# Reordering the weight split, the first loads of x and the entry to the router in a fused attention, state-space and router kernel

## The edit

Four pieces. (1) In a splitting turn GpSimd subtracts the low half ahead of the first residual addition instead of behind the copy of values, and SyncE issues the next load ahead of the two stores. (2) Stage B's program on SyncE is written out, and the first two loads of x for stage C stand at its turns 3 and 4 instead of 5 and 6. (3) At the passage from C to D the router's statistics, normalization, transposes, raw product and logits of its first tile stand earlier; the sums of squares of the last tile are formed by 16 products on TensorE instead of two additions on GpSimd and 4 products. The last group and its last turns are written out on VectorE. (4) In a router turn VectorE takes the statistics ahead of the mixed addition, and ScalarE's scaling stands ahead of its copies of raw logits and weights.

```diff
+        def norm_sums_of_tiles(pe, it):
+            pe.wait_ge(c_sq.sem, c_sq.at(it, 1))
+            pe.wait_ge(c_ysc.sem, c_ysc.at(it, 1))
+            for q in range(4):
+                for t in range(4):
+                    mm = pe.matmul(bank[5][:, q:q + 1], y[:, t, q * P:(q + 1) * P], ones[:, 0:1], start=t == 0, stop=t == 3)
+            mm.then_inc(c_norm.sem, 1)
...
# VectorE, a turn of stage C
             add_out(dve, it, u, 1)
+            if tail:
+                d_dve_stats(dve, 0, first=True)
             add_out(dve, it, u, 2)
...
# SyncE, a splitting turn of stage A
+                    load_split(sp, (r - SPLITS - 1) * 2 + par + 1)
                     store_split(sp, (r - SPLITS - 1) * 2 + par)
-                    load_split(sp, (r - SPLITS - 1) * 2 + par + 1)
...
# SyncE, stage B
-                if isinstance(u, int) and TILES - 3 <= u < TILES - 1:
-                    n = u - (TILES - 3)
+                if 3 <= u < 5:
+                    n = u - 3
                     sp.wait_ge(b_st[n].sem, b_st[n].at(0, 16))
                     sp.sem_inc(stand, 1)
                     sp.dma_start(xT[:, n], xt_d[n]).then_inc(c_xt[n].sem, 16)
...
# GpSimd, a turn of stage A
+                if split is not None:
+                    pool_low(pool, split)
                 pool_residual(pool, i, 0)
                 if not late:
                     pool_values(pool, i + 2, par, r + 1)
-                if split is not None:
-                    pool_low(pool, split)
...
# GpSimd, passage
-            pool.wait_ge(c_proj.sem, c_proj.at(G * TILES - 1, CT + GATES))
             pool.memset(d_zero, 0.0).then_inc(d_z.sem, 1)
             pool.wait_ge(d_z.sem, 1)
             d_pool(pool, 0)
-            c_pool_turn(pool, G * TILES, last=True)
+            pool.wait_ge(c_rms.sem, c_rms.at(G * TILES, 1))
+            pool.tensor_tensor(rr, ms, half_neg[:, :], ALU.pow).then_inc(c_r.sem, 1)
             d_pool(pool, 1)
...
# ScalarE, passage and router turn
+            act.wait_ge(c_proj.sem, c_proj.at(G * TILES - 1, CT + GATES))
+            act.sem_inc(stand, 1)
+            d_act_norm(act, 0, 0, first=True)
+            d_act_x(act, 0, first=True)
             square_gated(act, G * TILES, 1)
             square(act, G * TILES)
             y_high(act, G * TILES, 1)
-            d_act_norm(act, 0, 0, first=True)
+            d_act_raw(act, 0, first=True)
             act.preload_act_table_set("exp_and_others")
-            d_act_x(act, 0, first=True)
+            d_act_exp(act, 0)
             d_act_norm(act, 1, 1, first=True)
-            d_act_raw(act, 0, first=True)

             def d_turn(n, par, first=False, late=False, last=False):
-                d_act_exp(act, n)
+                if not first:
+                    d_act_exp(act, n)
                 if not last:
                     d_act_x(act, n + 1)
+                d_act_scaled(act, n, par, first)
+                if not last:
                     d_act_raw(act, n + 1)
                 d_act_w(act, n, first)
-                d_act_scaled(act, n, par, first)
...
# VectorE, passage and router turn
-            dve.wait_ge(c_acc.sem, c_acc.at(G * TILES - 1, 4))
-            d_dve_stats(dve, 0, first=True)
             y_root(dve, G * TILES)
...
             mean_square(dve, G * TILES)
+            dve.wait_ge(d_w.sem, 64)
+            d_dve_logits(dve, 0)
+            row_scale(dve, G * TILES)
             d_dve_stats(dve, 1)
-            row_scale(dve, G * TILES)
-            for q in range(4):
+            add_out(dve, G * TILES, 0, 0)
+            d_dve_choose(dve, 0)
+            for q in range(1, 4):
                 add_out(dve, G * TILES, 0, q)
-            dve.wait_ge(d_w.sem, 64)
-            dve.wait_ge(c_acc.sem, c_acc.at(G * TILES, 4))

             def d_turn(n, par, first=False, late=False, last=False):
-                d_dve_logits(dve, n)
-                d_dve_choose(dve, n)
+                if not first:
+                    d_dve_logits(dve, n)
+                    d_dve_choose(dve, n)
+                if not late:
+                    d_dve_stats(dve, n + 2)
                 if not first:
                     d_dve_mixed(dve, n - 1)
-                if not late:
-                    d_dve_stats(dve, n + 2)
...
# TensorE, passage
-            total_square(pe, G * TILES)
-            norm_sums(pe, G * TILES)
-            out_product(pe, G * TILES, 0)
             d_pe_x(pe, 0, 0, first=True)
-            out_product(pe, G * TILES, 1)
             pe.wait_ge(d_w.sem, 64)
             d_pe_raw(pe, 0)
-            out_product(pe, G * TILES, 2)
+            total_square(pe, G * TILES)
+            norm_sums_of_tiles(pe, G * TILES)
             d_pe_logits(pe, 0, first=True)
-            out_product(pe, G * TILES, 3)
+            for q in range(4):
+                out_product(pe, G * TILES, q)
+            pe.wait_ge(c_acc.sem, c_acc.at(G * TILES, 4))
```

More of the change, by code:

```diff
@@ L1027, in add_out, with c_dve_turn @@
                                      op0=ALU.mult, op1=ALU.add).then_inc(c_acc.sem, 1)
-        def c_dve_turn(dve, g, j, par):
+        def c_dve_turn(dve, g, j, par, tail=False):
             it = g * TILES + j * 2 + par
@@ L1098, in c_dve_turn, with c_pool_turn @@
             add_out(dve, it, u, 3)
-        def c_pool_turn(pool, it, last=False):
-            if not last:
-                pool_low(pool, it + TILES)
+        def c_pool_turn(pool, it):
+            pool_low(pool, it + TILES)
             pool.wait_ge(c_sq.sem, c_sq.at(it, 1))
@@ L1205, in build @@
         d_sx = view(4, DM)
[L1206 to L1211, removed]
         wr = view(KT, E)
@@ L1216, in build @@
         d_z = signal("d_z", 1)
+        d_stats = small[:, 0:24].rearrange("p (q s) -> p q s", q=4)
+        d_mv = small[:, 24:32].rearrange("p (q s) -> p q s", q=4)
+        d_vpe = small[:, 32:36]
+        d_rstd = small[:, 36:40]
+        d_shift = small[:, 40:48].rearrange("p (s q) -> p s q", s=2)
+        d_zero = small[:, 48:52]
         d_w = signal("d_w", 64)
@@ L1457, in _, with b_turn @@
             store_x(sp, 0, 0)
-            def b_turn(u, r, par, first=False, last=False):
-                if isinstance(u, int) and TILES - 3 <= u < TILES - 1:
-                    n = u - (TILES - 3)
+            def b_turn(u, par, first=False, last=False):
+                if 3 <= u < 5:
+                    n = u - 3
                     sp.wait_ge(b_st[n].sem, b_st[n].at(0, 16))
@@ L1474, in b_turn @@
                 load_square(sp, TILES + 1 + u)
-            b_turns(sp, b_turn)
+            for u in range(TILES):
+                b_turn(u, (u + 1) % 2, first=u == 0, last=u == TILES - 1)
             c_sp(sp)
@@ L1681, in _ @@
             dve.wait_ge(c_init.sem, 3)
-            with dve.Fori(0, G) as g:
+            with dve.Fori(0, G - 1) as g:
                 c_dve_group(dve, g)
@@ L1686, in _ @@
                     c_dve_turn(dve, g, j, 1)
+            c_dve_group(dve, G - 1)
+            with dve.Fori(0, 3) as j:
+                c_dve_turn(dve, G - 1, j, 0)
+                c_dve_turn(dve, G - 1, j, 1)
+            c_dve_turn(dve, G - 1, 3, 0)
+            c_dve_turn(dve, G - 1, 3, 1, tail=True)
             y_add(dve, G * TILES, 0)
```

## The program it belongs to

```python
x = x + cross_attention(layernorm(x), ctx, ctx, mask)        # 32 heads of 16
# state-space layer (64 heads of 64, state 128, 8 groups):
proj = layernorm(x) @ in_proj_w.T                           # gate, x, B, C, dt
xBC = silu(causal_conv4(proj_xBC))
dt = softplus(dt + dt_bias); state = state * exp(dt * A) + dt * x * B; y = state . C + x * D
yn = y * rsqrt(mean(y * y per group) + eps) * norm_weight * silu(gate)
x = x + yn @ out_proj_w.T
# router layer:
flat = layernorm(x)
scores = softmax(flat @ router_weight.T + router_bias)      # 64 experts
w = top 8 of scores
x = x + flat * sum(w) + w_dense @ expert_bias
```

## Where the time went without the edit

| | us |
|---|---|
| median of three runs (lowest, highest) | 3418.48 (3416.52, 3418.85) |
| profiled execution | 3417.97, span 3416.0 |
| TensorE busy (matmul) | 3214.4 (94%) |
| VectorE busy | 2745.0 (80%) |
| ScalarE busy | 1931.4 (57%) |
| GpSimd busy | 926.1 (27%) |

### One profiled run, no edit

One profiled execution on the slowest core, in us unless ns is written; L12 is line 12 of the kernel. 1 busy time (PEld: TensorE's weight loads), 2 busy tenths in 40 slices (PEclk: granted clock), 3 DMA queues, 4 the chain that ended last, 5 costly groups with the idle time before them and its releaser, 6 DMA issues. The chain is left out here.

```text
span 3416.0 us, 80018 instructions
## 1 busy us (share of the span) xinstructions
PE 3214.4 (94%) x27964; PEld 1747.9 (51%) x27964; DVE 2745.0 (80%) x4063; ACT 1931.4 (57%) x2938; POOL 926.1 (27%) x685
## 2 busy tenths in 40 slices
PE   7867878999999999999999999999999999999975
PEld 5655654555555555555555555555555555555543
DVE  8976997888888888888888888888888888888876
ACT  7877876555555555555555555555555555555545
POOL 7776841111111111111111111111111111211124
PEclk9988998999999999999999999999999999999988
DMA  2222125322332233224223422242223223322212
GB/s 79 60 62 74 32 93 157 95 84 83 112 94 81 81 116 90 81 81 124 81 81 81 124 81 81 81 124 81 81 82 124 81 81 87 118 81 81 69 34 86
DMA packets 141141, 299.48 MB, mean 88 GB/s; under 512 B 15009, under 2 KB 60705, under 8 KB 131873
## 3 DMA queue, kind: packets, MB, share of 16 engines
q1 hardware_dynamic: 138912, 290.44, 28.9%
q0 software_dynamic: 2176, 8.39, 0.7%
HBM read 247.93 MB, written 50.86 MB: 87 GB/s over the span
## 5 line engine op out<-in xcount | busy, mean ns | idle before, releaser
L786 PE MATMUL bank<-work 128*128 128x512 f16 x7680 | 1713.5, 380 | 0.0
L786 PEld LDWEIGHTS bank<-work 128*128 128x128 f16 x7680 | 736.6, 99 | 860.7 <-issue 2.7
L1043 DVE SCALAR_TENSOR_TENSOR work<-bank,cw,work 128x488 f32<-128x488 f32 (+2 forms) x1152 | 840.7, 730 | 207.4 <-ACT work L926 136.8
L826 PE MATMUL bank<-work 128*128 128x512 f16 x3120 | 707.9, 380 | 0.0
L931 ACT ACTIVATE work<-work 128x512 f32<-128x512 f32 x384 | 241.6, 629 | 736.3 <-DVE work L1043 735.7
L272 POOL TENSOR_TENSOR work<-work 128x896 f16<-128x896 f32 x72 | 165.2, 2294 | 1756.9 <-ACT work L267 1756.9
L926 ACT ACTIVATE work<-bank,cb,cw 128x512 f32<-128x512 f32 x384 | 297.2, 774 | 551.5 <-PE bank L786 551.5
L826 PEld LDWEIGHTS bank<-work 128*128 128x128 f16 x3120 | 305.9, 98 | 326.4 <-issue 3.6
L1056 DVE TENSOR_TENSOR_SCAN work<-work,eye 128x512 f32<-128x512 f32 x256 | 409.9, 1622 | 0.0
L1026 DVE SCALAR_TENSOR_TENSOR acc<-bank,work,acc 128x512 f32 x260 | 194.2, 747 | 221.0 <-PE bank L826 221.0
L405 POOL TENSOR_TENSOR work<-work,small 128x1024 f32<-128x1024 f32 x128 | 242.3, 1897 | 49.7 <-DVE small L394 49.6
(11 more groups left out here) (147 smaller groups left out, 3376.2 us busy)
## 6 DMA issues: line engine op xcount, KB each, us to landing
work<-in_w_all SPq DMA_DIRECT2D x154, 448.0 KB, 4.3
work<-xt SPq DMA_DIRECT2D x64, 1024.0 KB, 4.8
work<-da SPq DMA_DIRECT2D x128, 512.0 KB, 7.0
w_split<-work SPq DMA_DIRECT2D x72, 320.0 KB, 7.1
work<-w_split SPq DMA_DIRECT2D x24, 512.0 KB, 4.2
wo_split<-work SPq DMA_DIRECT2D x72, 128.0 KB, 7.5
acc<-in_x SPq DMA_DIRECT2D x32, 256.0 KB, 3.4
work<-w_split SPq DMA_DIRECT2D x8, 1024.0 KB, 5.8
```

The lines of the kernel that those rows point to most:

```text
L786: mm = pe.matmul(b[:, :], w_g[:, w_part, n, k, :], xT[:, par, x_part, k, :], start=s == 0, stop=s == len(steps) - 1)
L826: mm = pe.matmul(bank[6 + q % 2][:, :], yn[:, y_part, t, q * P:(q + 1) * P], w_o[:, w_part, t, :], start=s == 0, stop=s == len(steps) - 1)
L1043: dve.scalar_tensor_tensor(out=o[:, :, s:], in0=h[:, :, 0:SEQ - s], scalar=cw[:, bass.ds(i, 1), tap], in1=o[:, :, s:], op0=ALU.mult, op1=A ...
```

## A guess before measuring

The prediction took TensorE to bound the long projection loop, unchanged, and summed four gains outside it: 27 + 2 + 7 + 11 = 47 us off 3418.5, so 3371 us, between 3358 and 3387.

## On the chip

Change in run time: -1.8%.

After the change the kernel takes 3355.26 us (median of four runs, 3354.55 to 3357.81), against 3417.5 us before: 62 us less, a ratio of 0.9819 with a 95% interval of 0.9808 to 0.9831. The profiled execution took 3354.55 us, its span is 3352.8 us.

What follows compares the result with a forecast made beforehand.

Steps and rivals of the forecast that it cites:

- Splitting turns: Stage A: ScalarE's 4.4 us wait for the next load goes in seven of eight turns, 31 us, 27 kept.
- First loads of x: End of stage B: less DMA traffic there, about 2 us gained.
- Projection loop: The long projection loop, bounded by TensorE, was expected unchanged.
- Entry into the router: Router's transposes and products moved into earlier idle time, sums taken by TensorE: products end some 7 us earlier.
- Router turns: Statistics ahead of the 2.47 us mixed add: about 2.2 us goes in each of five turns, 11 us.
- The way to the other side: Projection loop: lower granted clock after fuller stage A costs 54 us, ending about 3425 us; chance of slower 0.02.

## Afterwards

### Why the prediction was right in kind and short in size

The forecast was 47 us off, 3371 us with a range down to 3358; the time was 3355.3, some 62 us off. The largest piece acted by the mechanism named for it, and the way forecast was right; the sum was too small by 15 us, and more than half of that is one term.

**Splitting turns: 27 forecast, 35 measured, the main cause of the gain and of the miss.** The step of the prediction that failed was "seven waits of 4.4 us make 31, of which I keep 27, as ScalarE, VectorE or the stores may then bound the turn". The waits themselves were sized well: ScalarE waited 31.9 us for the load in the seven turns before and 3.2 after, so 28.7 us of waiting went where 27 were counted. But a wait was taken for the length of what it delays, and what it does to the rest of the turn was put at nothing. That term measured 6.7 us (35.4 less 28.7).

The turn was a loop: load, scaling, rounding, low half, stores, next load; its length was 18.6 us. What a broken loop can give is the distance to the next bound, and this was to be read beforehand: ScalarE was busy 91.1 of 130.5 us, or 13.0 us of each 18.6. So about 5.6 us a turn could go, not 4.4; 5.1 went, and 5.7 in a kernel where no scaling waits and ScalarE's work took 12.8 us a turn. That the load held the loop is shown by three runs. With this piece alone in the old kernel the time was 3381.9 us, 35.1 us less. With a second set of buffers, so that no scaling waits, and the low half left where it was, it was 3376.3 us, ScalarE then busy 82.96 of 84 us: the low half's place on GpSimd costs nothing once the load is there. With the low half moved but the load still behind the stores it was 3392.7 us: the order on the queue carried 11 of the 35 us.

The 6.7 us beyond the waits go with TensorE's clock, which the prediction named only as a way to a slower end and only in the projection loop. While ScalarE waited for the load, TensorE stood idle, its granted clock fell to half (1.2 GHz), and the products that ScalarE needs next came late (its waits for them were 5.9 us in the seven turns before and 0.6 after). With the same work of ScalarE, the stretch from a scaling to the subtraction of the low half took 9.81 us in the one turn before at a clock of 1.00, and 10.47 to 11.30 us in the six turns at about 0.70, 6.8 us more in all. With the second set of buffers all seven turns had 1.00 and 9.80 to 9.82 us. A run with extra transposes in TensorE's idle time was meant to settle it and kept the full clock behind a wait in one turn only; that turn took 9.75 us there, while the time as a whole did not move (3414.7 us, ratio 0.9993, 0.9983 to 1.0002), as the clock still fell in five turns and the transposes stood in the way in the first. So the clock's share is read from traces at both clocks; no run holds the clock up in every turn with the wait left in.

**First loads of x: 2 forecast, 2.1 measured** between the end of stage A and the first projection product. The size agrees by luck as far as the runs show: the same stretch took 117.3 us before and 115.1 after, and between 114.9 and 118.2 us in the six experiments, none of which moves these loads. So no gain of this piece is shown, nor its reason.

**Projection loop: no change forecast, 3.3 us measured.** This was the step "which I expect unchanged". The diff took VectorE's last group out of the loop over groups for the sake of the router's first statistics, and with nothing but that its eight turns took 336.4 us and not 339.2, as after the change: in the loop form TensorE waits in every second turn for an activation that follows VectorE's convolution, and loses 0.7 us there. The wait is gone in the last group, also in the six of its turns that still run in a loop over pairs; that the group's number in a register is what delayed VectorE is likely and was not tried by itself. The same wait stands in the seven other groups: if taking them out did the same there, about 20 us more would go, an estimate from 28 turns of 0.7 us. The remaining half microsecond fell in the loop's first group.

**Entry into the router: 7 forecast, 9.4 measured.** The products ended only 5.0 us earlier (last addition at 3259.57 against 3305.77, less the 41.2 us gained before). TensorE's wait for the sums fell from 6.6 to 1.4 us, but the sum had put the new products at nothing, and the 16 took 6.66 us where four had taken 1.86, both at about half the full clock (0.53 and 0.50). The other 4.4 us came in the first router turn, which the sum had left out: logits and choice of the first tile were done by then. Both sizes are read from the two traces; no run separates them.

**Router turns: 11 forecast, 11.3 measured in five steps, but only partly by the reason given.** The prediction named VectorE's mixed addition of 2.47 us ahead of the statistics. With that order alone changed, the step fell from 13.7 to 12.3 us, 6.8 us in five steps, and the kernel from 3417.6 to 3409.3 us (ratio 0.9975, 0.9965 to 0.9986). Then the turn hung on ScalarE's order, which stood some 2 us in front of its copy of the raw logits; after the whole change, with the scaling ahead of that copy, this wait is gone and the step is 11.4 us. The size was right by luck: the reason given carries 6.8 of the 11.3 us, and the sum named no other.

**The way to the other side**, a lower granted clock in the projection loop, did not come: the clock stood at 1.00 there in both traces, and a group took 339.35 us in both.

### What to carry to other kernels

When a wait closes a loop over several engines, the price of removing it is not its length: it is at most about the step of the loop less the busy time of the engine that will bound it next, here 5.6 us a turn where the wait had 4.4 and 5.1 went. Look also at what the wait does to TensorE's clock, and take a turn without the wait as the measure. A transfer that the next step needs goes ahead of those that only free a buffer: here two stores ahead of it cost each step 1.5 us on average. Before a small gain is booked, look at the same stretch in kernels that do not touch it. And look at what a diff does to code it only rewrites: taking a group out of a loop can move a wait by itself.

### What the runs showed of the hardware

TensorE's clock fell where another engine's wait left it idle, and the loss showed on that other engine: in the kernel before, TensorE stood idle from 269.9 to 275.3 us, around the end of a 4.5 us wait of ScalarE, its granted clock was 0.50 (1.2 GHz) from 272.2 to 278.2 us, and the stretch from ScalarE's scaling to GpSimd's subtraction took 10.75 us there, against 9.81 us where the clock was 1.00.

Twenty-eight extra transposes in each of eight turns raised the granted clock of that stretch from 0.84 to 0.93 and did not shorten it (130.5 us in both): the clock still fell in five of seven turns, and in the first the transposes delayed ScalarE by 1.5 us.

A load of 448 KB held back by two stores on one queue started about 1.5 us later, and seven such steps cost 10.8 us of the kernel's time: here the order of issue on SyncE's queue stood on the loop.

VectorE's loop over groups cost TensorE 0.7 us in every second turn of the projection loop, seen as a wait of only 0.20 us in the profile's column; the rest of the 0.7 us appears under no name.
